# RWKV layer ahead of three attention layers: mixes in tiles of their own, later splits, channel mixing begun in the tail

### What does this kernel compute?

```python
xn = _ln(x, ln1_w, ln1_b)
sx = _token_shift(xn, state[:, i1])
xxx = jnp.tanh((xn + sx * maa_x) @ maa_w1).reshape(b, l, 5, 1, EXTRA_MAA)
xxx = jnp.matmul(xxx, maa_w2).reshape(b, l, 5, E)
x5 = xn[:, :, None] + sx[:, :, None] * (maa_stack + xxx)
w = jnp.exp(-jnp.exp(time_decay + jnp.tanh(x5[:, :, 1] @ decay_w1) @ decay_w2))
r = x5[:, :, 3] @ Wr.T;  k = x5[:, :, 0] @ Wk.T;  v = x5[:, :, 2] @ Wv.T
g = jax.nn.silu(x5[:, :, 4] @ Wg.T)
# per head (32 heads of 16), step by step over the tokens:
a = k_t[:, :, :, None] * v_t[:, :, None, :]
out = jnp.einsum('bhk,bhkd->bhd', r_t, u * a + s);  s = a + w_t[:, :, :, None] * s
att = group_norm(outs) * gn_w + gn_b
x = x + att * g @ Wo.T
xn2 = _ln(x, ln2_w, ln2_b);  sx2 = _token_shift(xn2, state[:, i0])
rr = jax.nn.sigmoid((xn2 + sx2 * ffn_maa_r) @ ffn_Wr.T)
kk = jnp.square(jax.nn.relu((xn2 + sx2 * ffn_maa_k) @ ffn_Wk.T))
x = x + rr * (kk @ ffn_Wv.T)
```

### Which lines change?

The mixes for v and the decays go to a pair of tiles of their own (which lies over rT, state and tmp, not in use then), so that no mix waits for the projections of the one before; all mixes, projections and decays rotate over five banks (0, 1, 6, 2, 5) in place of three (0, 1, 6). The mixes for keys and decays are issued between the v projections, and the first keys between the mixes for r. The split of the weights of the first values (first half) and three passes of splitting the context (second half) move from ahead of the steps to among them; other splits and SyncE's orders for their weights come some steps later. The mixes and the first receptances of the channel mixing (for the first half) are done in the tail of the recurrence, its key projections are the first work of the next stage, and the second half's norm, receptances and keys come behind the first half's values. Tiles are laid out anew for this.

```diff
-ORDER = (["v", "k", "r", "v1_0", "g", "o", "v", "r", "k"] + [f"v1_{g}" for g in range(1, MADE)] + ["g", "o", "fr", "fk"]
-         + ["fv", "q1_0", "k1_0", "o1_0"] + [f"{w}1_{g}" for g in range(1, G) for w in ("qko" if g < MADE else "qkvo")] + UNIQUE[UNIQUE.index("q2_0"):])
+ORDER = (["v", "k", "r", "v1_0", "g", "o", "v", "k", "r"] + [f"v1_{g}" for g in range(1, MADE)] + ["g", "o", "fr", "fk"]
...
-SLOT = ([0, 1, 0, 2, 1, 0, 1, 1, 0] + [2] * (MADE - 1) + [0, 1, 0, 1]
-        + [2, 3, 0, 1] + [(n + 2) % NSLOT for n in range(len(ORDER) - ORDER.index("q1_1"))])
+SLOT = ([1, 0, 1, 2, 0, 1, 0, 0, 1] + [2] * (MADE - 1) + [0, 1, 0, 2]
+        + [3, 1, 0, 2] + [(n + 3) % NSLOT for n in range(len(ORDER) - ORDER.index("q1_1"))])
...
-MIX_SLOT = {2: 0, 0: 0, 1: 1, 3: 1, 4: 0}
+MIX_SLOT = {2: 2, 0: 0, 1: 2, 3: 1, 4: 0}
+MIX_BANKS = (0, 1, 6, 2, 5)
...
+SPLIT_AT = [{"v1": 3, "g": 12, "o": 20}, {"g": 9, "o": 17}]
+LOAD_AT = [{"g": 8, "o": 15, "next": 24}, {"o": 13, "next": 22}]
+CX_LATE = {1: 13, 3: 14, 6: 15}
...
-        keys = [("mix", half, 2, c) for c in range(C)] + [("v", half, o) for o in range(C)]
-        keys += [("mix", half, 0, c) for c in range(C)] + [("mix", half, 1, c) for c in range(C)] + [("dec1", half)]
-        keys += [("mix", half, 3, c) for c in range(C)] + [("dec2", half, c) for c in range(C)]
-        keys += [("k", half, 0), ("r", half, 0)]
+        keys = [("mix", half, 2, c) for c in range(C)]
+        for o in range(C):
+            keys += [("v", half, o)] + [("mix", half, o // 2, 2 * (o % 2) + i) for i in range(2)]
+        keys += [("dec1", half), ("mix", half, 3, 0), ("mix", half, 3, 1), ("k", half, 0), ("mix", half, 3, 2), ("mix", half, 3, 3)]
+        keys += [("dec2", half, c) for c in range(C)] + [("r", half, 0)]
         if half:
             tail(k, 0)
-        u.rotate(keys, [0, 1, 6])
+        u.rotate(keys, MIX_BANKS)
+        for n, key in enumerate(keys):
+            k.last_mixed[half, MIX_BANKS[n % len(MIX_BANKS)]] = key
...
+    if half:
+        for c in range(C):
+            k.banks.use(("xm", "r", 0, c), (6, 2)[c % 2], True)
+        for b in range(HB):
+            k.banks.use(("rr", b), (5, 2)[b % 2])
+        for c in range(C):
+            k.banks.use(("xm", "k", 0, c), 6, True)
...
+            if half and c == 3:
+                pe_centre(k, 0, C - 1)
+                pe.wait_ge(*k.scan_done[0, 63])
             pe_mix(k, half, 2, c)
-            if half and c == 2:
-                pe_centre(k, 0, C - 1)
         for o in range(C):
             for c in range(C):
                 pe_project(k, half, "v", o, c)
             if half and o == 0:
                 pe_variance(k, 0, C - 1)
+                pe.wait_ge(*k.outer_done[0, 63])
             if half and o == 1:
                 pe_spread_root(k, 0, C - 1)
-        for c in range(C):
-            pe_mix(k, half, 0, c)
+            for i in range(2):
+                pe_mix(k, half, o // 2, 2 * (o % 2) + i)
         if half:
             for i in range(HB):
                 pe_out_chunks(k, 0, i, range(C))
+        pe_decay(k, half)
+        pe_mix(k, half, 3, 0)
+        pe_mix(k, half, 3, 1)
         for c in range(C):
-            pe_mix(k, half, 1, c)
-        pe_decay(k, half)
-        for c in range(C):
-            pe_mix(k, half, 3, c)
+            pe_project(k, half, "k", 0, c)
+        pe_mix(k, half, 3, 2)
+        pe_mix(k, half, 3, 3)
         pe_decay_out(k, half)
         if half == 0:
             pe.wait_ge(k.rec_loaded, 48)
-        for name in "kr":
-            for c in range(C):
-                pe_project(k, half, name, 0, c)
+        for c in range(C):
+            pe_project(k, half, "r", 0, c)
...
     pe_out_chunks(k, 1, 2, range(C - 1))
+    pe_out_chunks(k, 1, 3, range(C - 1))
     pe_variance(k, 1, C - 1)
-    pe_out_chunks(k, 1, 3, range(C - 1))
+    pe.wait_ge(*k.outer_done[1, 63])
+    pe_receptance(k, 0)
     pe_spread_root(k, 1, C - 1)
+    pe_receptance(k, 1)
+    pe_receptance(k, 2)
     for i in range(HB):
         pe_out_chunks(k, 1, i, range(C - 1, C))
+    pe_receptance(k, 3)
...
-    if j == 2:
+    if j == 0:
         return ("gate", half - 1, C - 1) if half else None
-    if j == 1:
+    if j == 3:
         return ("out", half - 1, HB - 1) if half else None
-    return {0: ("v", half, C - 1), 3: ("dec1", half), 4: ("k", half, C - 1)}[j]
+    return {2: None, 1: ("v", half, C - 1), 4: ("k", half, C - 1)}[j]
 def act_mix(k, half, j, c):
     act = k.nc.scalar
     act.wait_ge(*k.x5_done[half, j, c])
     if c == 0 and x_slot_free(half, j):
         act.wait_ge(*k.banks.filled(x_slot_free(half, j)))
+    if c == 0 and half and j == 2:
+        act.wait_ge(*k.y_done[0, 63])
...
-            if n == 9:
+            if n == SPLIT_AT[half].get("v1"):
+                act_split_weight(k, W_VALUES[0])
+            if n == SPLIT_AT[half]["g"]:
                 act_split_weight(k, w["g"])
-            if n == 14:
+            if n == SPLIT_AT[half]["o"]:
                 act_split_weight(k, w["o"])
...
+    for c in range(3):
+        act_xm(k, "r", 0, c)
     act_square(k, 1, C - 1)
+    act_xm(k, "r", 0, 3)
+    act_split_weight(k, W_FFN["fk"])
     act_root(k, 1, C - 1)
+    act_xm(k, "k", 0, 0)
+    act_xm(k, "k", 0, 1)
     act_gated(k, 1, C - 1)
+    act_xm(k, "k", 0, 2)
+    act.wait_ge(*k.outer_done[1, 63])
+    act_receptance(k, 0)
+    act_xm(k, "k", 0, 3)
+    act_receptance(k, 1)
+    act_split_weight(k, W_FFN["fv"])
+    act_receptance(k, 2)
...
+    dve_xm(k, "r", 0, 0)
+    dve.wait_ge(*k.scan_done[1, 63])
+    dve_xm(k, "r", 0, 1)
     dve_att(k, 1, C - 1)
+    dve_xm_low(k, "r", 0, 0)
+    dve_xm(k, "r", 0, 2)
     dve_centre(k, 1, C - 1)
+    dve_xm_low(k, "r", 0, 1)
+    dve_xm(k, "r", 0, 3)
+    dve_xm_low(k, "r", 0, 2)
+    dve_xm_low(k, "r", 0, 3)
+    dve_xm(k, "k", 0, 0)
     dve_variance(k, 1, C - 1)
+    dve_xm_low(k, "k", 0, 0)
+    dve_xm(k, "k", 0, 1)
     dve_scale(k, 1, C - 1)
     dve_gated(k, 1, C - 1)
-    dve_rwkv_out(k, 1)
+    dve_xm_low(k, "k", 0, 1)
+    dve_xm(k, "k", 0, 2)
+    dve_xm_low(k, "k", 0, 2)
+    dve_xm(k, "k", 0, 3)
+    dve_xm_low(k, "k", 0, 3)
...
+            pool_split_weight(k, w["k"])
             pool_cx(k, 8)
             pool_cx(k, 9)
         pool_split_weight(k, w["r"])
-        if half:
-            pool_cx(k, 10)
-            pool_cx(k, 11)
-            pool_split_weight(k, w["k"])
-        for m in range(12 if half else 4, 8 * half + 8):
+        for m in range(10 if half else 4, 13 if half else 8):
             pool_cx(k, m)
-        if half == 0:
-            pool_split_weight(k, W_VALUES[0])
...
+            if half and n in CX_LATE:
+                pool_cx_high(k, CX_LATE[n])
+            if half and n - 1 in CX_LATE:
+                pool_cx_low(k, CX_LATE[n - 1])
+            if n == SPLIT_AT[half].get("v1"):
+                pool_split_weight(k, W_VALUES[0])
+            if n == SPLIT_AT[half]["g"]:
                 pool_split_weight(k, w["g"])
-            if n == 14:
+            if n == SPLIT_AT[half]["o"]:
                 pool_split_weight(k, w["o"])
...
-            sp_load_weight(k, w["k"])
-            sp_cx_pass(k, 10, 14)
-        sp_load_weight(k, w["g"])
+            sp_load_weight(k, w["r"])
+            sp_cx_pass(k, 10, 13)
+            sp_load_weight(k, w["g"])
         for n in range(64):
             o, d = n // S0, n % S0
             sp_spread(k, half, n + 4)
-            if half and n < 2:
-                sp_cx_store(k, 14 + n)
+            if half and n - 3 in CX_LATE:
+                sp_cx_pass(k, CX_LATE[n - 3], CX_LATE[n - 3] + 1)
+            if n == LOAD_AT[half].get("g"):
+                sp_load_weight(k, w["g"])
...
 def pe_ffn(k):
-    pe_receptance(k, 0)
-    pe_receptance(k, 1)
-    for i in range(HB):
-        pe_norm_turn(k, "ln2", 1, i)
-    pe_receptance(k, 2)
-    pe_receptance(k, 3)
     for o in range(C):
         pe_ffn_keys(k, 0, o)
-    for b in range(HB, B):
-        pe_receptance(k, b)
-    for b in range(HB):
+    pe_norm_turn(k, "ln2", 1, 0)
+    pe_norm_turn(k, "ln2", 1, 1)
+    pe_ffn_values(k, 0)
+    pe_norm_turn(k, "ln2", 1, 2)
+    pe_norm_turn(k, "ln2", 1, 3)
+    for b in range(1, HB):
         pe_ffn_values(k, b)
         if b >= 2:
             pe_first_turn(k, b - 2)
+    for b in range(HB, B):
+        pe_receptance(k, b)
+        if b < 6:
...
+    dve_rwkv_out(k, 1)
+    for i in range(HB):
+        k.nc.vector.wait_ge(*k.banks.drained(("out", 1, i)))
     dve_moments(k, [k.X[:, HB + i, :] for i in range(HB)], ("ln2", 1))
-    dve_xms(k, "r", 0)
-    for i in range(HB):
+    dve_square(k, 0, 0)
+    dve_square(k, 0, 1)
+    dve_square_low(k, 0, 0)
+    for i in range(2):
         dve_z(k, "ln2", 1, i, z_before("ln2", 1, i))
-    dve_xms(k, "k", 0)
+    dve_square(k, 0, 2)
+    dve_square_low(k, 0, 1)
+    dve_square(k, 0, 3)
+    dve_square_low(k, 0, 2)
+    dve_square_low(k, 0, 3)
+    for i in range(2, HB):
+        dve_z(k, "ln2", 1, i, z_before("ln2", 1, i))
```

(132 more changed lines are left out.)

110 lines of the change are left out of this document (46 added, 64 removed).

### What does the profiler show before the change?

One profiled execution on the slowest core, in us unless ns is written; L12 is line 12 of the kernel. 1 busy time (PEld: TensorE's weight loads), 2 busy tenths in 40 slices (PEclk: granted clock), 3 DMA queues, 4 the chain that ended last, 5 costly groups with the idle time before them and its releaser, 6 DMA issues.

```text
span 3250.9 us, 43824 instructions
## 1 busy us (share of the span) xinstructions
PE 3082.3 (95%) x16648; PEld 2570.6 (79%) x16648; DVE 1358.9 (42%) x3056; ACT 1114.3 (34%) x2492; POOL 1008.2 (31%) x938
## 2 busy tenths in 40 slices
PE   6899888899999999999999999999899999998999
PEld 3555556898988888888888989888778877777887
DVE  5784876433333333333333323333411255553134
ACT  2333335333223222332232222233233355554332
POOL 4564553223113122232121221132244233345420
PEclk8898898999999999999999999999999999988999
DMA  6554641343122122122121121121011210111132
GB/s 212 184 181 157 193 147 55 117 139 108 55 73 100 71 77 84 63 78 74 71 90 71 71 85 57 72 102 59 35 59 45 80 39 29 43 36 55 52 113 89
DMA packets 96119, 285.93 MB, mean 88 GB/s; under 512 B 8280, under 2 KB 54872, under 8 KB 87080
## 3 DMA queue, kind: packets, MB, share of 16 engines
q1 hardware_dynamic: 95432, 282.44, 25.3%
q10 hardware_dynamic: 480, 0.69, 0.1%
HBM read 260.94 MB, written 22.15 MB: 87 GB/s over the span
## 4 chain that ended last, share of the span: by engine, by line
PE 77%; POOL 6%; DVE 6%; ACT 5%; issue 4%; DMA 2%; POOLq 0%; SPq 0%; ACTq 0%; DVEq 0%
PE bank L179 22%; PE bank L180 21%; PE bank L181 21%; PE bank L1790 5%; POOL W_lo L219 3%; PE bank L1775 2%; PE bank L2384 2%; DMA W_raw<-in_weights 2%; ACT W_hi L210 1%; PE bank L634 1%; DVE max L1983 1%; ACT prob L1872 1%; POOL y L1214 1%; PE bank L2398 1%; POOL x L1214 1%
## 5 line engine op out<-in xcount | busy, mean ns | idle before, releaser
L2064 POOL TENSOR_SCALAR prob<-prob,inverse 112x376 f32<-112x376 f32 x256 | 144.2, 583 | 1286.3 <-DVE inverse L1989 1286.3
L219 POOL TENSOR_TENSOR W_lo<-W_raw,W_hi 128x1024 fp32r<-128x1024 f32 x138 | 330.1, 2415 | 161.7 <-ACT W_hi L210 158.1
L179 PE MATMUL bank<-ctx_hi,W_hi 128*128 128x376 f32 x1024 | 353.5, 345 | 4.3 <-DVE K_lo L261 2.8
L261 DVE SCALAR_TENSOR_TENSOR K_lo<-bank,vectors,K_hi 128x375 fp32r<-128x375 f32 (+1 forms) x288 | 172.9, 606 | 411.1 <-ACT K_hi L252 411.1
L180 PE MATMUL bank<-ctx_lo,W_hi 128*128 128x376 f32 x1024 | 343.4, 335 | 0.0
L181 PE MATMUL bank<-ctx_hi,W_lo 128*128 128x376 f32 x1024 | 342.8, 335 | 0.0
L179 PE MATMUL bank<-act_hi,W_hi 128*128 128x448 f32 x800 | 319.4, 399 | 9.8 <-DVEq L338 5.6
L180 PE MATMUL bank<-act_lo,W_hi 128*128 128x448 f32 x800 | 299.0, 374 | 0.0
L1936 DVE TENSOR_TENSOR V<-bank,bv 128x512 f32<-128x512 f32 x168 | 116.2, 692 | 437.1 <-PE bank L1790 236.1
L181 PE MATMUL bank<-act_hi,W_lo 128*128 128x448 f32 x800 | 298.6, 373 | 0.0
L1872 ACT ACTIVATE prob<-bank,minus 112x376 f32<-112x376 f32 x256 | 143.7, 574 | 433.4 <-DVE minus L1986 433.4
(11 more groups left out here) (259 smaller groups left out, 6380.6 us busy)
## 6 DMA issues: line engine op xcount, KB each, us to landing
W_raw<-in_weights SPq DMA_DIRECT2D x69, 1024.0 KB, 4.9
ctx_hi<-ctx_split SPq DMA_DIRECT2D x64, 752.0 KB, 4.3
ctx_lo<-ctx_split SPq DMA_DIRECT2D x64, 752.0 KB, 5.8
v_spread<-v_rows SPq DMA_DIRECT2D x128, 224.0 KB
att<-in_ctxT SPq DMA_DIRECT2D x16, 376.0 KB, 5.3
ctx_split<-W_hi SPq DMA_DIRECT2D x16, 376.0 KB, 3.9
ctx_split<-W_lo SPq DMA_DIRECT2D x16, 376.0 KB, 4.9
W_hi<-ctx_split SPq DMA_DIRECT2D x32, 188.0 KB, 4.1
```

What stands on the lines that cost most here:

```text
L179: nc.tensor.matmul(dst, left[0], right[0], start=first, stop=False)
L219: pool.tensor_tensor(k.Wl[:, slot, cs, :], k.Wraw[:, cs, :], k.Wh[:, slot, cs, :].bitcast(F32), ALU.subtract).then_inc(*k.w_low.now((n, i)))
L261: dve.scalar_tensor_tensor(out=low, in0=src, scalar=bias, in1=high.bitcast(F32), op0=ALU.add, op1=ALU.subtract).then_inc(*k.banks.draining ...
L2064: pool.tensor_scalar(k.Pm[:, h, :], k.Pm[:, h, :], k.rsum[:, h:h + 1], 1.0, ALU.mult, ALU.mult).then_inc(*k.prob_done.now((n, h)))
```

### How long did it take before?

| | |
|---|---|
| time, median of 3 | 3248.79 us (3243.31 to 3250.49) |
| the profiled execution | 3252.24 us, its span 3250.9 us |
| PE (matmul) busy | 3082.3 us, 95% |
| VectorE busy | 1358.9 us, 42% |
| ScalarE busy | 1114.3 us, 34% |
| GpSimd busy | 1008.2 us, 31% |
| mean granted clock of TensorE | 0.968 of full speed |

### What was predicted before the run?

The prediction took PE's bank waits and low clock ahead of the steps, and PE's waits and clock in the tail, as the time to win. 8 + 9 + 12 - 5 = 24 us gave 3225 us, range 3205 to 3244 us.

### Faster or slower?

Run time stayed within half a per cent, down by 0.2%.

The changed kernel takes 3242.24 us (median of 20 executions, 3232.63 to 3247.41) against 3248.04 us of the kernel before: a ratio of 0.998 (95% interval 0.9973 to 0.9987), 5.8 us less. The profiled execution took 3242.16 us, 10.1 us less than the profiled one of before; 5.3 us of these lie in the part that the change touches, the rest in the attention stages behind it, and the medians do not bear the rest out.

The account below looks back on a forecast made before the run.

Parts of the forecast that it names:

- the stretches ahead of the steps: Ahead of each half's recurrence: fewer bank waits and a higher clock win 8 us (first half) and 9 us (second).
- the tail: Recurrence tail and channel mixing: earlier receptances and keys win 12 of 15 us of PE waits and low clock.
- given back in the steps: Among the steps: moved weight and context splits add about 10 us on GpSimd, half counted, 5 us lost.
- The two waits named: In the tail: PE waits 3.30 us for the last gated chunk and 5.99 us for the first channel mix.
- The sentence on the slower ending: Splits felt whole, mixes gaining only that, PE waiting some 20 us for second half's norm: 3269 us; slower 0.07.

### Why was the prediction right in direction and wrong in size?

The prediction had 8 and 9 us from the stretches ahead of the steps, 12 us from the tail, and 5 us given back in the steps, 24 us in all; 5.8 us were measured. The 3242.24 us lie in its range only because the range reached up to 3244. **The main cause is the steps: they gave back 13.1 us, more than the 11.6 us that the two stretches won.** What is left is the tail: with the tail and the channel mixing as before, the rest of the change took 3249.95 us against 3248.35 before, no gain at all. Against the forecast the steps cost 8.1 us more, and the stretches and the tail gave 5.4 and 5.2 us less.

- *Stretches, 17 us forecast, 11.6 measured.* The mechanism was right. PE's waits for a bank between mixes went from 6.9 us to none, and the granted clock rose from 0.72 to 0.87 and from 0.80 to 0.87. The size was not: the prediction took 8 of the 10 us that the full clock would give the first half, the clock went about half of the way there, and 4.4 us came; of the 9 us for the second half 7.2 came.
- *Given back, 5 us forecast, 13.1 measured. This is the step that failed.* It counted GpSimd's added work among the steps, about 10 us, and took half of it as hidden. That the work left ahead of the steps would end later, and hold up the first steps, it put at nothing. The larger part, 8.4 us, is in the second half, and there 5.7 us are shown to come from the order of the work (steps are counted from 0). GpSimd runs its own program in order. Before, it split r's weight, then two context passes, then k's weight; after, it splits k's weight, and those two passes stand behind r's, the second split. ScalarE makes the high part for the second split at 300.70 in place of 294.13, and GpSimd stands idle; GpSimd of before, then of the changed kernel:

```profile
277.70 4.75 POOL L219 TENSOR_TENSOR W_lo<-W_raw,W_hi 128x1024 fp32r<-128x1024 f32 x2
...
295.25 4.66 POOL L219 TENSOR_TENSOR W_lo<-W_raw,W_hi 128x1024 fp32r<-128x1024 f32 x2 [7.20 <-ACT W_hi L210]
...
312.45 1.78 POOL L333 TENSOR_TENSOR W_lo<-att,W_hi 128x752 fp32r<-128x752 f32 x1
...
322.50 1.07 POOL L1214 TENSOR_TENSOR y<-state,rT 128x448 f32<-128x448 f32 x1 [8.27 <-DVE state L1052]
```

```profile
287.41 1.82 POOL L340 TENSOR_TENSOR W_lo<-att,W_hi 128x752 fp32r<-128x752 f32 x1
301.82 4.67 POOL L219 TENSOR_TENSOR W_lo<-W_raw,W_hi 128x1024 fp32r<-128x1024 f32 x2 [12.59 <-ACT W_hi L210]
...
315.32 1.79 POOL L340 TENSOR_TENSOR W_lo<-att,W_hi 128x752 fp32r<-128x752 f32 x1
```

  In these lines the number in brackets is the idle time before, and what ended it. Before, GpSimd had done its last pass at 314.2 and waited 8.27 us for the first scan; after, it is idle 12.59 us at the second weight split and ends the third of six passes behind it at 317.1, 2.7 us after the first scan (314.41) began. The Trainium skill, "PSUM — Partial Sum Buffer", section "Engine vs sequencer instructions", says that the queues of ScalarE, VectorE and GpSimd are strictly first in, first out; the trace agrees: in those 12.59 us no pass behind the split was begun, though the next one's context was ordered at 287.54. SyncE's orders go out in its program's order too: it stores what GpSimd splits, and the spread of v for step 4 stands behind that store and behind a 1,024 KB load. SyncE, then VectorE of the changed kernel:

```profile
317.14 0.36 SPq L319 DMA_DIRECT2D ctx_split<-W_hi  x1
...
318.65 0.98 SPq L196 DMA_DIRECT2D W_raw<-in_weights  x1
319.68 8.85 SPq L1381 DMA_DIRECT2D v_spread<-v_rows  x5
```

```profile
314.41 1.10 DVE L1119 TENSOR_TENSOR_SCAN state<-bank,state 128x452 f32<-128x452 f32 x1 [1.42 <-issue]
...
327.32 0.62 DVE L1109 TENSOR_TENSOR state<-v_spread,bank 128x448 f32<-128x448 f32 x1 [8.77 <-DMA v_spread<-v_rows]
```

  VectorE waits 8.77 us there, for a spread ordered 5.3 us after the first scan began. Before, it was ordered 1.3 us ahead of the first scan (321.32), and the wait was 0.76 us; SyncE, then VectorE of before:

```profile
320.05 0.58 SPq L1287 DMA_DIRECT2D v_spread<-v_rows  x1
```

```profile
327.73 0.62 DVE L1042 TENSOR_TENSOR state<-v_spread,bank 128x448 f32<-128x448 f32 x1 [0.76 <-DMA v_spread<-v_rows]
```

  The scan of step 4 so starts at 329.38 after and at 328.27 before: the 6.9 us by which the first scan came earlier are gone four steps on. That the order is the cause is shown by taking it away. With two context passes moved ahead of that weight split, a third ahead of the steps, and the load ordered behind three more spreads, the wait is 1.21 us, the steps take 150.1 us in place of 155.8, and the kernel 3235.61 us, 5.3 us less than the changed kernel beside it. With the passes alone moved the steps take 151.0 us, so the load is worth about 0.9. Moving the load and one pass's transfers behind those spreads, without the passes, only shifted the wait to step 7 (5.74 us; steps 155.4 us). These kernels with moved passes also have one pass, 2.6 us of GpSimd's time, fewer among the steps; but less work among the steps is not the cause, for with every pass ahead of the steps and the order ahead of them kept, the last pass ended at 330.6, the wait was 13.02 us and the steps took 158.5 us.

  Of the 8.4 us, 2.7 stay over the 147.4 of before. They come between the steps 20 and 28, which take 22.3 us before, 24.7 in the changed kernel and also with the passes and the load moved, and 20.8 with the late splits and orders put back; which of those does it was not tried apart.
- *The first half's 4.7 us* were not settled. The trace shows a weight split of 4.72 us on GpSimd among the first steps and VectorE waiting 2.38 us for GpSimd behind it; but with that split back ahead of the steps the half took 150.4 us, with a wait of 4.72 us for a spread of v in its place. The six traces that leave this half as changed show 149.7 to 152.1 us, against 145.4 before.
- *Tail, 12 us forecast, 6.8 measured by the traces, 7.7 by the medians with the tail alone put back.* The stretch behind the last scan takes 800.7 to 805.4 us in the six traces with the new tail, and 808.0 and 809.9 in the two with the old one. The two waits named, 3.30 and 5.99 us, are gone, one of 2.55 us stands in their place, and the clock rose from 0.86 to 0.94. What was missed is that the norm ahead of the first attention is now the next thing PE waits for: 14.4 us at its turns, against 8.1. So PE's waits at the turns and for the chunks, receptances and values together fell only from 22.9 to 18.5 us. The sentence on the slower ending had named some 20 us of waiting for the second half's own norm; that wait, 1.9 us before, did not come at all.

The terms as measured, 11.6 + 6.8 - 13.1, make 5.3 us.

### What carries over to other kernels?

A start that comes earlier is worth only what every engine that feeds the next stage can follow. Before counting it, look in the timeline at when the other engines' side work ends, and whether the change moves that too: here it had ended 8.27 us ahead of its first use, more than the 6.9 us that were won, but the same change put two passes behind a weight split that came 6.6 us later. Work moved later is not priced by its busy time alone, but by what stands behind it in the same engine's order, on the issuing engine's queue as well. Undo one part at a time and read the same step's start in each trace: when a wait only moves three steps on, its cause still stands.

### What did the runs show of the hardware?

A 224 KB spread of v took 6.3 and 6.4 us from its order to the end of VectorE's wait where it was ordered ahead of the 1,024 KB load (314.49 to 320.83; 315.41 to 321.83 in another kernel), and 7.6 to 10.6 us where it was ordered right behind it (319.68 to 327.32, 317.03 to 325.42, 318.72 to 328.31, 321.64 to 332.25). That the load makes the difference is not shown: the context's transfers ran at the same time, and in the kernel before, where the load was ordered 13 us earlier (306.99), a spread took 7.7 us too (320.05 to 327.73). The Trainium skill, "DMA: Bandwidth & Descriptors", section "Queues, rings and completion order", says that each SDMA engine takes its descriptors in ring order; no run here shows what that costs a spread.

A better clock in a stretch did not show in PE's busy time there: with 0.87 in place of 0.72 PE was busy 35.89 in place of 35.96 us of the same 40 us, but issued 107 matmuls in place of 83. The two windows do not hold quite the same work.
